# A 4-layer tower on one Trainium2 chip: cosine and sine halves of the recurrence joined, and the bias product put one slot ahead

### What does this kernel compute?

```python
def sconv(x, phazor_c, last_conv_c):            # x: batch x length x 128
    r = jnp.abs(phazor_c)
    p = jnp.tanh(r) * jnp.exp(1j * jnp.angle(phazor_c))
    prog = p[None, :] ** jnp.arange(L, dtype=jnp.float32)[:, None]
    filt_fft = jnp.fft.fft(prog, n=2 * L, axis=0)
    x_fft = jnp.fft.fft(x.astype(jnp.complex64), n=2 * L, axis=1)
    conv = jnp.fft.ifft(filt_fft[None] * x_fft, axis=1)[:, :L]
    conv = conv + last_conv_c[None, None, :] * prog[None] * p[None, None, :]
    return conv.real.astype(x.dtype)

def body(h, p):                                 # one layer, 4 of them
    l1w, l1b, pr, pi, lr, li, scl, l2w, l2b, w1, b1_, w2, b2_ = p
    y = jax.nn.silu(layernorm(h, l1w, l1b))
    y = sconv(y, pr + 1j * pi, lr + 1j * li)
    h = h + y * scl
    y = layernorm(h, l2w, l2b)
    y = jax.nn.silu(jnp.einsum('bld,fd->blf', y, w1) + b1_)
    y = jnp.einsum('blf,df->bld', y, w2) + b2_
    return (h + y, None)
```

### What was edited?

The tables of cos and sin get one more column, and `us`, `scan_c` and `scan_s` go: VectorE multiplies `act_s` (broadcast) by both tables in one instruction of 2 x 129 elements, runs one scan over all 258, and multiplies both halves by the tables in one instruction of 2 x 128. Element 128 of the first half carries the start value of the sine scan, and the modulus tile has its zero there, so that the scan forgets the cosine half and starts the sine half from that value. ScalarE fills the modulus tile once, ahead of the slots, and GpSimd a column of ones in `act_s`. GpSimd has no product of its own in the slot any more. Both conv products wait for the one product. The bias product of piece k moves from the slot in which its W1 and W2 run to the end of the slot before, behind the last transpose.

```diff
--- before.py
+++ after.py
@@ -26,6 +26,7 @@
 ER = E * RK
 AR = ER + E
 WC = AR + L
+HS = H + 1
 WH = WC // 2
 AH = A // 2
 
@@ -172,7 +173,7 @@
         ident = held(ctx, "ident", [P, P])
         over_l = held(ctx, "over_l", [P, P])
         rotations = ExitStack()
-        turn_t = held(rotations, "turn_t", [P, 2, NL, H])
+        turn_t = held(rotations, "turn_t", [P, 2, NL, HS])
         cos_t, sin_t = turn_t[:, 0], turn_t[:, 1]
         diag = held(rotations, "diag", [P, NL, D])
         rotations.close()
@@ -224,11 +225,9 @@
         ve = held(ctx, "ve", [P, 2, 2])
         rs = held(ctx, "rs", [P, 2, 2])
         xn = held(ctx, "xn", [P, 2, 2, D])
-        act_s = held(ctx, "act_s", [P, 2, H])
-        uc = held(ctx, "uc", [P, 2, H])
-        us = held(ctx, "us", [P, 2, H])
-        scan_c = held(ctx, "scan_c", [P, 2, H])
-        scan_s = held(ctx, "scan_s", [P, 2, H])
+        act_s = held(ctx, "act_s", [P, 2, HS])
+        uc = held(ctx, "uc", [P, 2, 2, HS])
+        scan = held(ctx, "scan", [P, 2, 2, HS])
         zb = held(ctx, "zb", [P, 2, H])
         hid = held(ctx, "hid", [P, 2, FC, H])
         xz = held(ctx, "xz", [P, 2, D])
@@ -241,6 +240,9 @@
         rsf = held(ctx, "rsf", [P, 2, 2])
         xh = held(ctx, "xh", [P, 2, A, H], F32R)
         xl = held(ctx, "xl", [P, 2, A, H], F32R)
+        both_scans = ExitStack()
+        modulus = held(both_scans, "modulus", [P, NL, 2, HS])
+        both_scans.close()
         h1 = held(ctx, "h1", [P, C, L])
         arc = held(ctx, "arc", [P, 2, AR])
         top = held(ctx, "top", [P, 2, 8])
@@ -280,8 +282,8 @@
 
         (t_bn, t_mv, t_xn, t_tp, t_s) = ([sem(f"t_{n}{w}") for w in "12"] for n in ("bn", "mv", "xn", "tp", "s"))
         t_ve, t_rs = sem("t_ve"), sem("t_rs")
-        (t_uc, t_us, t_sc, t_ss, t_mc, t_ms, t_conv, t_w1, t_hid, t_w2) = (
-            sem("t_" + n) for n in ("uc", "us", "sc", "ss", "mc", "ms", "conv", "w1", "hid", "w2"))
+        (t_one, t_mod, t_uc, t_sc, t_ms, t_conv, t_w1, t_hid, t_w2) = (
+            sem("t_" + n) for n in ("one", "mod", "uc", "sc", "ms", "conv", "w1", "hid", "w2"))
 
         w_hi, w_lo, w_rest, w_sum, w_sums = (sem("w_" + n) for n in ("hi", "lo", "rest", "sum", "sums"))
 
@@ -432,6 +434,9 @@
             tt(ire, ire, c1, ALU.subtract)
             step(tt(iim, iim, c2, ALU.add))
             step(g.tensor_scalar(iim, iim, -1.0, None, ALU.mult))
+
+            g.tensor_copy(cos_t[:, :, H], iim)
+            g.memset(sin_t[:, :, H:HS], 0.0)
             g.memset(cos_t[:, :, 0:1], 1.0)
             step(g.memset(sin_t[:, :, 0:1], 0.0))
             g.tensor_copy(cos_t[:, :, 1], cr)
@@ -471,6 +476,8 @@
             kernel_rstd(1)
 
 
+            pool.wait_ge(s_kve, len(STATISTICS))
+            g.memset(act_s[:, :, H:HS], 1.0).then_inc(t_one, 1)
             pool.wait_ge(s_tower, 48)
             pool.wait_ge(s_turned, len(ON_TENSOR))
 
@@ -499,11 +506,6 @@
 
             def slot(t, stage):
                 k = stage[1]
-                if k is not None:
-                    c, lay, u = seqs[k]
-                    pool.wait_ge(t_s[0], k + 1)
-                    wait(pool, t_ss, k - 1)
-                    tt(us[:, u], act_s[:, u], sin_t[:, lay], ALU.mult).then_inc(t_us, 1)
                 w = normed(stage)
                 if w is not None:
                     pool.wait_ge(t_ve, t + 1)
@@ -662,6 +664,13 @@
             act.wait_ge(s_rest, 48)
 
             act.wait_ge(s_gram, len(STATISTICS))
+
+            act.wait_ge(s_tanh, 1)
+            for l in range(NL):
+                ins = a(modulus[:, l], cols[:, 6, l:l + 1].unsqueeze(2).broadcast_to([P, 2, HS]), ACT.Copy)
+            ins.then_inc(t_mod, 1)
+            act.wait_ge(t_mod, 1)
+            a(modulus[:, :, 0, H], modulus[:, :, 0, 0], ACT.Copy, scale=0.0).then_inc(t_mod, 1)
             act.wait_ge(s_turned, len(ON_TENSOR))
 
             def leading(i):
@@ -703,9 +712,8 @@
                 if k is not None:
                     c, lay, u = seqs[k]
                     act.wait_ge(t_tp[0], k + 1)
-                    wait(act, t_us, k - 1)
                     wait(act, t_uc, k - 1)
-                    a(act_s[:, u], psum[:, 0, 0:H], ACT.Silu, bias=vec(LN1B + lay),
+                    a(act_s[:, u, 0:H], psum[:, 0, 0:H], ACT.Silu, bias=vec(LN1B + lay),
                       scale=vec(LN1W + lay)).then_inc(t_s[0], 1)
                 if t == LAST_PAIR0 + 1:
                     front_z(0)
@@ -996,24 +1004,21 @@
                     c, lay, u = seqs[k]
                     if k == 0:
                         dve.wait_ge(s_turned, len(ON_TENSOR))
+                        dve.wait_ge(t_one, 1)
+                        dve.wait_ge(t_mod, 2)
                     dve.wait_ge(t_s[0], k + 1)
-                    tt(uc[:, u], act_s[:, u], cos_t[:, lay], ALU.mult).then_inc(t_uc, 1)
+                    tt(uc[:, u], act_s[:, u].unsqueeze(1).broadcast_to([P, 2, HS]), turn_t[:, :, lay],
+                       ALU.mult).then_inc(t_uc, 1)
                 if k is not None:
-                    modulus = cols[:, 6, lay:lay + 1].broadcast_to([P, H])
                     dve.wait_ge(t_uc, k + 1)
 
                     wait(dve, t_conv, k - 1)
-                    v.tensor_tensor_scan(scan_c[:, u], modulus, uc[:, u], cols[:, 12, lay:lay + 1], ALU.mult,
+                    v.tensor_tensor_scan(scan[:, u].rearrange("p x n -> p (x n)"), modulus[:, lay].rearrange("p x n -> p (x n)"),
+                                         uc[:, u].rearrange("p x n -> p (x n)"), cols[:, 12, lay:lay + 1], ALU.mult,
                                          ALU.add).then_inc(t_sc, 1)
                 if k is not None:
-                    dve.wait_ge(t_us, k + 1)
-                    v.tensor_tensor_scan(scan_s[:, u], modulus, us[:, u], cols[:, 13, lay:lay + 1], ALU.mult,
-                                         ALU.add).then_inc(t_ss, 1)
-                if k is not None:
                     dve.wait_ge(t_sc, k + 1)
-                    tt(scan_c[:, u], scan_c[:, u], cos_t[:, lay], ALU.mult).then_inc(t_mc, 1)
-                    dve.wait_ge(t_ss, k + 1)
-                    tt(scan_s[:, u], scan_s[:, u], sin_t[:, lay], ALU.mult).then_inc(t_ms, 1)
+                    tt(scan[:, u, :, 0:H], scan[:, u, :, 0:H], turn_t[:, :, lay, 0:H], ALU.mult).then_inc(t_ms, 1)
                 if t == LAST_PAIR0 + 1:
                     front_statistics(0)
                 for n in reversed(norms):
@@ -1354,13 +1359,16 @@
                 if FC - 1 in pieces:
                     ins.then_inc(t_w2, 1)
 
+            def biased(k):
+
+                c, lay, u = seqs[k]
+                mm(psum[:, STREAM[c], 0:D], ident[:, 0:1].broadcast_to([P, H]), b2[:, lay], start=False, stop=False,
+                   skip_group_check=True)
+
             def slot(t, stage):
                 last, k = stage[3], stage[1]
                 if last is not None:
                     hidden(t, last)
-                    c, lay, u = seqs[last]
-                    mm(psum[:, STREAM[c], 0:D], ident[:, 0:1].broadcast_to([P, H]), b2[:, lay], start=False, stop=False,
-                       skip_group_check=True)
                     if t == LAST_PAIR0 + 2:
                         front_wout(0)
 
@@ -1371,16 +1379,17 @@
                     c, lay, u = seqs[k]
                     if k == 0:
                         pe.wait_ge(s_diag, 1)
-                    pe.wait_ge(t_mc, k + 1)
-                    mm(psum[:, STREAM[c], 0:D], scan_c[:, u], diag[:, lay], start=False, stop=False, skip_group_check=True)
                     pe.wait_ge(t_ms, k + 1)
-                    mm(psum[:, STREAM[c], 0:D], scan_s[:, u], diag[:, lay], start=False, stop=True, skip_group_check=True).then_inc(t_conv, 1)
+                    mm(psum[:, STREAM[c], 0:D], scan[:, u, 0, 0:H], diag[:, lay], start=False, stop=False, skip_group_check=True)
+                    mm(psum[:, STREAM[c], 0:D], scan[:, u, 1, 0:H], diag[:, lay], start=False, stop=True, skip_group_check=True).then_inc(t_conv, 1)
                 if stage[2] is not None:
                     turned(stage[2], 1)
                 if last is not None:
                     outer(last, (3,))
                 if stage[0] is not None:
                     turned(stage[0], 0)
+                if stage[2] is not None:
+                    biased(stage[2])
                 if t == LAST_PAIR0 + 1:
                     front_turned(0)
 
```

### What did one profiled run look like?

One profiled execution on the slowest core, in us unless ns is written; L12 is line 12 of the kernel. 1 busy time (PEld: TensorE's weight loads), 2 busy tenths in 40 slices (PEclk: granted clock), 3 DMA queues, 4 the chain that ended last, 5 costly groups with the idle time before them and its releaser, 6 DMA issues.

```text
span 223.2 us, 4516 instructions; the slowest of 8 cores (219.0 to 223.2 us)
## 1 busy us (share of the span) xinstructions
PE 192.6 (86%) x1596; PEld 163.4 (73%) x1596; DVE 179.7 (81%) x496; ACT 125.2 (56%) x335; POOL 101.7 (46%) x147
## 2 busy tenths in 40 slices
PE   0376999899999995379999999998999999999992
PEld 0342456756988994268988988887899899899892
DVE  4999999989999734786999999847889786866852
ACT  5999995367868761546888887862250210311000
POOL 7887000445545202654888888895140400410500
PEclk9997999999999999658999999999999999999998
DMA  4999994000000000000000000000000201102002
GB/s 103 290 318 336 286 348 149 0 0 3 3 3 3 0 3 3 0 0 3 0 0 4 0 1 3 0 0 3 1 0 0 97 0 45 52 0 94 1 3 94
DMA packets 5862, 12.55 MB, mean 56 GB/s; under 512 B 592, under 2 KB 3536, under 8 KB 5328
## 3 DMA queue, kind: packets, MB, share of 16 engines
q1 hardware_dynamic: 5840, 12.26, 17.1%
HBM read 10.16 MB, written 2.10 MB: 55 GB/s over the span
## 4 chain that ended last, share of the span: by engine, by line
PE 77%; DVE 12%; ACT 5%; issue 3%; DMA 1%; POOL 1%; POOLq 0%; DVEq 0%; ACTq 0%
PE psum L1345 8%; PE psum L1260 8%; PE psum L1416 7%; PE psum L1417 7%; PE psum L1418 7%; PE psum L1179 7%; PE psum L1352 5%; PE psum L1281 4%; PE psum L1292 3%; ACT zb L700 3%; PE psum L1375 2%; PE psum L1191 2%; PE psum L1192 2%; PE psum L1377 2%; PE psum L1362 2%
## 5 line engine op out<-in xcount | busy, mean ns | idle before, releaser
L1416 PE MATMUL psum<-wbh,xh 128*128 128x324 f32 (+1 forms) x96 | 33.4, 348 | 1.0 <-DVE xl L1080 0.9
L1418 PE MATMUL psum<-wbh,xl 128*128 128x324 f32 (+1 forms) x96 | 32.5, 339 | 0.0
L1417 PE MATMUL psum<-wbl,xh 128*128 128x324 f32 (+1 forms) x96 | 32.5, 339 | 0.0
L469 POOL TENSOR_TENSOR much_d<-much_d 128x480 f32<-128x480 f32 x15 | 18.1, 1207 | 23.4 <-DVE fine_d L324 23.4
L653 ACT ACTIVATE kt<-psum 64x128 f32<-64x128 f32 x62 | 24.2, 390 | 1.8 <-PE psum L1260 0.9
L494 POOL TENSOR_TENSOR wbl<-wraw,wbh 128x580 fp32r<-128x580 f32 x16 | 22.6, 1417 | 5.1 <-DVE scan_s L1016 4.7
L1345 PE MATMUL psum<-zb,w 128*128 128x128 f32 x128 | 19.5, 297 | 3.5 <-ACT zb L700 3.5
L321 DVE TENSOR_TENSOR much_d<-psum,far_d 128x512 f32<-128x512 f32 (+1 forms) x32 | 20.0, 665 | 2.1 <-PE psum L1260 1.8
L1345 PEld LDWEIGHTS psum<-zb,w 128*128 128x128 f32 x128 | 16.3, 199 | 6.9 <-ACT zb L700 6.9
L535 POOL TENSOR_TENSOR rso<-rso,powers 128x1 f32<-128x1 f32 x4 | 2.6, 648 | 39.8 <-DVE rso L1104 39.8
L1260 PEld LDWEIGHTS psum<-much_d,fine_d 128*64 128x64 f32 x512 | 16.2, 138 | 5.8 <-POOL much_d L469 3.7
(11 more groups left out here) (252 smaller groups left out, 478.1 us busy)
## 6 DMA issues: line engine op xcount, KB each, us to landing
wraw<-wcat_t SPq DMA_DIRECT2D x4, 1160.0 KB, 14.4
w<-w_t SPq DMA_DIRECT2D x2, 1024.0 KB, 22.7
out<-h SPq DMA_DIRECT2D x8, 162.0 KB, 3.2
out<-h SPq DMA_DIRECT2D x4, 188.0 KB, 2.4
winm<-win_t SPq DMA_DIRECT2D x1, 512.0 KB, 6.9
woraw<-wout_t SPq DMA_DIRECT2D x1, 512.0 KB, 13.7
lbraw<-lora_b SPq DMA_DIRECT2D x1, 512.0 KB, 13.5
bbase<-bbase_in SPq DMA_DIRECT2D x1, 512.0 KB, 14.2
```

Source lines behind the costliest of these rows:

```text
L1416: mm(dst, xh[:, u, k, :], wbh[:, k, o:o + n], start=(k == 0), stop=False)
L1417: mm(dst, xh[:, u, k, :], wbl[:, k, o:o + n], start=False, stop=False)
L1418: return mm(dst, xl[:, u, k, :], wbh[:, k, o:o + n], start=False, stop=(bank == 4 and k == A - 1))
```

### How long did it take before?

| | |
|---|---|
| time, median of 3 runs | 225.45 us (225.1 to 247.21) |
| profiled execution: its time, and the span of its slowest core | 225.15 us, 223.2 us |
| spans of the 8 cores | 219.0 to 223.2 us |
| busy share of the span | TensorE 86%, VectorE 81%, ScalarE 56%, GpSimd 46% |
| 13 tower slots, 102.85 to 146.28 us: busy us of 43.43 | TensorE 40.51, VectorE 39.88, ScalarE 35.69, GpSimd 36.68 |
| TensorE idle ahead of W1, released by ScalarE's `zb` | 0.22 us at 122.25 us |
| ScalarE idle ahead of the first slot of the tower | 5.24 us, up to 88.24 us |

### What did the forecast say?

The prediction took a loop over VectorE's joined products, the conv products, transposes and `act_s` as the bound: 1.70 + 1.67 = 3.37 us, 0.14 over 3.23. Some 15 slots add 2.1 us to 225.45, rounded down to 227.3 us, range 224.4 to 229.3.

### Faster or slower?

Slower: a run takes 1.1% more time than it did.

| | before | after |
|---|---|---|
| time, median | 225.52 us | 227.66 us |
| ratio, with its 95% interval | | 1.0111 (1.0097 to 1.0124) |
| profiled execution: time, span of its slowest core (core 4 in both) | 225.15, 223.2 us | 227.54, 225.7 us |
| slot of the tower, mean of the last 11 intervals between starts of `act_s` on core 4 | 3.235 us | 3.434 us |
| first `act_s` to the first `zf` behind the tower, core 4 | 57.61 us | 60.00 us |

One of the four executions of before fell in the chip's slow state (247.21 us), and the ratio leaves it out.

A forecast was written before the change was run, and what follows sets the result against it.

The forecast's parts named there:

- The step that carried it: Tower slot: 1.70 us from `uc` to the conv products, 1.67 back to the next `uc`; 3.37 us, 0.14 over 3.23.
- the prediction's own price per element: VectorE's products: 448 elements take 0.636 us, 128 take 0.29, so a further element costs about 1.08 ns.
- the bias product on the chain: TensorE in the tower: the bias product costs 0.22 us per slot; moved, with nothing else changed, a slot lasts 3.01 us.
- VectorE's own work: VectorE in the tower's slots: its work stays about equal, since it takes over GpSimd's product; no size given.
- From slots to time: Tower: with some 15 slots, +2.1 us on 225.45, rounded down to 227.3 because the first slots have less work beside them.
- The fills of the modulus: ScalarE ahead of the first slot: the small fills fall into its 5.2 us of idle time.
- The scan's price: VectorE's joined scan: 0.75 us, from 0.45 for 128 elements and 130 more at some 2.3 ns.
- the way to a gain that the prediction named: VectorE: joined scan 0.6 us, and faster without GpSimd beside it; loop some 3.1 us, time 223.5 us; no chance given.

### Why was the prediction right in its time, and where its reasons were off?

**The main cause.** The slot of the tower (one step of its pipeline) went from 3.235 to 3.434 us because both conv products, on TensorE, wait for one product of VectorE over 256 elements, where the first could start while the sine half was still being multiplied. Joining that last product alone, in the kernel before, took the slot to 3.548 us and the time from 225.03 to 230.80 us (ratio 1.0257). Taking it apart again in the changed kernel brought the slot back from 3.434 to 3.337 us and the time to 225.75 us. In all seven kernels a slot is one round: VectorE makes `uc` (the first product), the scans and the last product or products; TensorE adds the conv products and, behind them, transposes; ScalarE makes `act_s` from a transpose; then comes the next `uc`, 0.03 us after `act_s` has ended. Cut at the end of the last product (means of eight steady slots of the profiled core):

| kernel | `uc` to the end of the last product | from there to the next `uc` | slot |
|---|---|---|---|
| before | 1.65 us | 1.59 us | 3.235 us |
| before, bias product moved alone | 1.65 | 1.59 | 3.235 |
| the whole change | 1.68 | 1.75 | 3.434 |
| the change, bias product in its old place | 1.68 | 1.76 | 3.435 |
| the change, last product in two again | 1.75 | 1.59 | 3.337 |
| the change, scan and last product in two again | 1.71 | 1.59 | 3.296 |
| before, last product joined | 1.79 | 1.76 | 3.548 |

The way back is 1.59 us in the four kernels whose last product is in two, and 1.75 to 1.76 in the three in which it is joined. These 0.17 us are the head start that the first conv product lost, and the other 0.03 us of the loss are VectorE's own longer way. Of the 0.31 us in the last row, 0.17 are the head start; the rest is that the joined product comes behind both scans, about 0.07 of it, by the trace, for a second wait that stood ahead of it in that kernel alone. VectorE also stands idle for 0.16 us per slot in the changed kernel until the second conv product has been added, ahead of the statistics that read it; that is the same delay, seen on VectorE.

**The forecast of the time held.** 227.3 us was forecast, a loss; 227.66 was measured. The step that carried it was a loop: from `uc` over the joined instructions to the conv products, and from them over the transposes and `act_s` to the next `uc`. It was put at 1.70 + 1.67 = 3.37 us; the trace has 1.73 + 1.70 = 3.43. The sizes within it were good: the joined first product 0.43 for 0.43, the scan 0.76 for 0.75 (the price of its further elements, 2.3 ns each, had been put in with no scan longer than 128 among its rows), the last product 0.43 for 0.40, the gaps between them and up to TensorE 0.11 for 0.12. By the prediction's own price per element, 0.29 us and 128 times 1.08 ns, the last product would have been 0.43.

**The step that failed: the bias product on the chain.** The prediction said that the chain goes over TensorE, that the bias product costs it 0.22 us per slot, and that without it a slot would last 3.01 us. With the bias product moved and nothing else changed, the slot stayed at 3.235 us (ratio 0.9984, interval to 1.0009); and in the joined kernel, putting it back in its old place left the slot at 3.435 us. The chain of waits had shown TensorE busy without a gap, and that was read as TensorE being the limit. But the weight load of the first conv product starts 0.06 us after the cosine product has ended, with the bias product ahead of it (124.02 to 124.08 us in the kernel before) and without it (123.76 to 123.82 us with the bias product moved), and the second conv product starts 1.82 us after `uc` in both. TensorE did the bias product in time in which VectorE's products were not ready. So the loop that the prediction priced for the changed kernel alone, 1.56 us from `uc` to the conv products and 1.67 back, set the slot of 3.23 us before the change too, and the bias product, which stood ahead of the conv products, was not on it. That the prediction still took the 3.37 us of its loop as the larger of the two figures is why this mistake did not reach the time.

**VectorE's own work.** The prediction said that it stays about equal. From `uc` to `xn` the starts went from 1.57 to 1.60 us, so it did, as a sum: the first product over 258 instead of 128 elements costs 0.13 us (0.46 instead of 0.33 from start to start, since VectorE takes over GpSimd's product), the one scan gives back 0.06 (from the start of scanning to the product behind it 0.79 us, before 0.85), and one last product instead of two gives back 0.04 (0.35 for 0.39). With the last product in two again the statistics wait no longer, and VectorE's longer way is all that is left of the loss: `uc` to `xn` (the normalisation behind the products) is 1.67 us (0.42 for the two products instead of 0.35), and the slot 3.337 us, still 0.10 over before. With the scan in two as well it is 3.296 us.

**From slots to time.** The prediction multiplied 0.14 us by 15 slots and rounded down; measured are 0.199 us in 12 intervals. The first three intervals do not follow the steady rhythm, and the third alone differs by over 1 us between the cores of one execution. That the per-slot figure was too small and the count too large partly cancelled; that the forecast came within 0.4 us is in this part luck.

**The fills of the modulus** took their place in idle time of ScalarE, as forecast: in the changed kernel they run from 85.46 to 87.04 us, and ScalarE's next instruction starts at 88.34 us after 1.30 us of idle time.

**The scan's price.** Over 130 further elements the scan took 0.30 us more (0.755 for 258 against 0.453 for 128), 2.3 ns each, while a product took 1.05 ns each (0.429 against 0.292). The Trainium skill, "DVE: opcode table, instruction layouts, handler registers and perf-mode slots", section "Datapath and trigger behaviour", says that the built-in scan feeds its result back to an earlier stage and so runs at half throughput; the traces agree, at 2.2 times the product's price. So the way to a gain that the prediction named, a joined scan of 0.6 us, was not there.

### What carries over to other kernels?

Before two instructions are joined, look at who reads the first half: a consumer on another engine that began on it loses its head start, and here that cost 0.17 us per slot, more than the 0.07 us by which the one product was shorter than the two. When several engines pass work round in a loop, the chain of waits can name one that is busy without a gap and yet does not set the pace; before it is relieved, look at the start of the first instruction on it that needs another engine's result: if that start follows the result at once, what stands ahead of it is free. A scan carries a second sequence at the price of its elements: with a zero multiplier between them the two halves took 0.79 us from the scan's start to the product behind it, and two scans of 128, with no product of GpSimd beside them, took 0.77, so the joined scan saved nothing.

### What did the runs show of the hardware that was not expected?

**Two products of two engines, side by side.** In the steady slots of the kernel before, GpSimd's product starts 0.04 us after VectorE's `uc`; in the first slot it starts 0.02 us ahead of it:

```profile
90.64 0.46 POOL L506 TENSOR_TENSOR us<-act_s,turn_t 128x128 f32<-128x128 f32 x1 [0.18 <-ACT act_s L708]
90.66 0.58 DVE L1000 TENSOR_TENSOR uc<-act_s,turn_t 128x128 f32<-128x128 f32 x1 [0.62 <-ACT act_s L708]
...
122.62 0.56 POOL L506 TENSOR_TENSOR us<-act_s,turn_t 128x128 f32<-128x128 f32 x1
```

Whichever came second took longer: `uc` 0.58 us instead of 0.29, GpSimd's product 0.56 us instead of 0.46. The cosine scan of 128 elements, which starts behind `uc` while GpSimd's product is still running, took 0.558 us in the steady slots. In the first slot of the same kernel GpSimd's product ended at 91.10, ahead of the scan at 91.28, and the scan took 0.48 us. In the run in which VectorE makes both first products and GpSimd makes none, the cosine scans took 0.48 us too (the 23 scans of 128 between 106 and 142 us lie between 0.457 and 0.485 us, the sine scans at the lower end). So GpSimd's help cost VectorE some 0.08 us per slot (0.85 us for both scans from start to start before, 0.77 in that run), over half of the 0.13 us that it saved.

The Trainium skill, "SBUF — State Buffer", section "SBUF: two separate sides", says that a VectorE instruction with two SBUF inputs and a GpSimd instruction that reads SBUF share a port pair, and that the later one is blocked for the whole of the other. The visible stretch, 0.07 us for the scan, is far less than the 0.28 us for which the two overlap. An estimate from the prices per element above brings the two together, if an instruction's fixed part runs beside the other one and only its elements wait: 128 elements of the scan at 2.3 ns are 0.30 us, and from the end of GpSimd's product at 123.19 that gives 123.49, where the scan ended at 123.47; 128 elements of `uc` at 1.05 ns are 0.13 us, and 91.10 + 0.13 = 91.23, where `uc` ended at 91.24. The reason is not tested by a run of its own.
